# Means times slot weights as five split products, logits over 128 rows, in one LM-tower kernel

## Chip, core and metric

The kernel runs as one program on one core of a Trainium2 chip. The metric is the device time in microseconds of one execution of the whole program; the time before is the median of three runs, 1548.31 us (1547.55 to 1549.18).

## What is computed

A token encoding, an attention with random features and a two-level soft mixture of experts, over 32 sequences of 256 tokens with 192 features. The change lies in the expert part, in the inner slot embeddings and the inner logits:

```python
yn = _l2norm(slots) * scale * gamma2[None, None, :, None, :]
means = yn.reshape(b, G, E1, m, ns, d).mean(axis=4)
se2 = jnp.einsum('bGkmd,kdf->bGkmf', means, w_slot2)
se2 = _l2norm(se2_reordered) * scale
logits2 = jnp.einsum('bGksd,bGkemd->bGksem', yn, se2)
disp2 = jax.nn.softmax(logits2, axis=3)
comb2 = jax.nn.softmax(logits2.reshape(b, G, E1, S1, E2 * m), -1)
slots2 = jnp.einsum('bGksd,bGksem->bGkemd', yn, disp2)
u = jnp.einsum('bGkemd,kedh->bGkemh', slots2, w1) + b1
```

with 8 experts (E1), 16 slots (S1), 4 inner experts (E2), 64 groups of 64 tokens and d = 192. Sum and mean differ by a factor that the l2 norm takes out.

## The kernel before

The program has four parts: `encode`, `attend`, `experts`, `combine`. The first two end at about 600 us of the span and leave the normalised slots in HBM (`yn_d`). `experts` then works expert by expert, and every expert has a front (slots to logits to `slots2`) and a back (`up`, `down`, `back`: the hidden layers and the mixing). `combine` writes the output.

Each engine has its own program and walks the same lists of steps. `ALONE` is the front of expert 0 with nothing beside it. `BOTH` is the back of expert k with the front of expert k + 1 set between its steps (`FRONT_AT` says after which); it runs for k = 0 to 6. `LAST` is the back of expert 7. So seven fronts run beside a back and one runs alone. Within an engine the order is fixed, and a step waits on semaphores for the engines before it. SP issues the loads: `load_front` for slots (`yk`), slot weights (`ws`) and biases, `load_w1`, `load_w2`, and in `LAST` `load_late` for what `combine` needs.

The steps of a front, in the order of their dependences:

- `turn_slots` i (0 to 7): TensorE transposes two tiles of slots (L1391), ScalarE copies them to `ykT` (L1764). The 192 features are two chunks of 96.
- `means` r (0 to 3): VectorE sums four slots each (L1584) into `mT`.
- `inner` r: TensorE multiplies means by slot weights in fp32 (L1405), ScalarE takes squares with their sums (L1779), VectorE computes `var` (L1593), GpSimd the power -1/2 (L1875), VectorE the `scale` (L1601).
- `turn_inner` i (0 to 7): TensorE transposes the result (L1415), ScalarE copies the even ones to `seT` (L1786), VectorE the odd ones (L1609).
- `logits` q, `turn_logits`, `exp`, `sums`, `turn_disp`, `slots2` (L1426 to L1467): logits, both softmaxes and the mixed slots. ScalarE and VectorE split the mixed slots into a rounded and a remaining part (`sAh`, `sAl`, `sB`).

In the back `up` n has ten fp32r products of 512 columns (L1505 to L1509): w1 was split into `w1h` (ScalarE, L1760) and `w1l` (GpSimd, L1864). ScalarE's gelu (L1822) and VectorE's product (L1684) follow; `up` n may start when VectorE has done `up` n - 2. `down` is fp32 (L1525), `back` too (L1543).

In `BOTH` the list begins: up 0, up 1, turn_slots 0, up 2, turn_slots 1 and 2, up 3, turn_slots 3 and 4, up 4, turn_slots 5, down 0, turn_slots 6 and 7, up 5, inner 0. `double` is ScalarE's copy of the slots' last 64 columns behind themselves (L1772), so that `slots2` can read 128 columns from column 128.

## Time and profile before

| | |
|---|---|
| median of three runs | 1548.31 us |
| the profiled execution's own time | 1550.71 us |
| its span, first to last instruction | 1548.9 us |
| mean granted TensorE clock, share of full | 0.968 |
| TensorE busy | 1359.6 us (88%) |
| VectorE busy | 901.4 us (58%) |
| ScalarE busy | 700.7 us (45%) |
| GpSimd busy | 424.6 us (27%) |
| first `up` of expert 0, and of expert 7 | 670.5 us, 1399.4 us |

The profile's page gives for each engine the busy time and its share of the span; PE is TensorE, DVE VectorE, ACT ScalarE, POOL GpSimd, SPq the queue of SP that issues the DMAs. A busy engine is not an engine at its best rate, and a share over the whole span is an average over stages with different limits: the experts' loop (670 to 1399 us) is seven periods of 103.9 to 105.0 us, and the opening before it (605 to 670 us) is one front alone.

### The profile page before, as it was taken

The numbers are of one execution on the slowest core, as the hardware profiler recorded it, in microseconds if no ns is written. First come the engines' busy times: TensorE is split into PE (matmuls) and PEld (weight loads), VectorE is DVE, ScalarE is ACT, GpSimd is POOL, SyncE is SP. The second block draws the span as 40 slices with busy tenths as digits, with TensorE's granted clock in tenths as the row PEclk, the third lists the DMA queues.
The fourth block names the chain that finished last, engine by engine and source line by source line (L and its number), as shares of the span: only waits on it lengthen the run. The fifth ranks groups of instructions, "written<-read, shape, count | busy, mean of one in ns | idle before, by whom it ended". The sixth has DMA issues, their size and how long they took to land. (4 is left out here: it accounts for less than half of the span.)

```text
span 1548.9 us, 26798 instructions
## 1 busy us (share of the span) xinstructions
PE 1359.6 (88%) x9528; PEld 1086.0 (70%) x9528; DVE 901.4 (58%) x1847; ACT 700.7 (45%) x1480; POOL 424.6 (27%) x343
## 2 busy tenths in 40 slices
PE   4389999999889995789999999999999999999844
PEld 2266666666667773578878878888888788887633
DVE  7637767777766563755655546647456566473234
ACT  5366555565425542454543544535545445353100
POOL 3604334443442221222222232222222322221100
PEclk9999999999989995999999999999999999999977
DMA  2000000000003325032442522523526225336887
GB/s 39 0 1 22 22 21 12 22 22 22 22 23 127 115 110 189 14 98 82 125 126 72 166 74 81 168 79 90 152 71 174 76 80 157 81 91 189 249 275 259
DMA packets 150887, 146.95 MB, mean 95 GB/s; under 512 B 9553, under 2 KB 145842, under 8 KB 150802
## 3 DMA queue, kind: packets, MB, share of 16 engines
q1 hardware_dynamic: 146450, 139.53, 30.2%
q10 hardware_dynamic: 4352, 6.29, 1.1%
q8 instruction: 53, 0.87, 0.2%
q14 instruction: 32, 0.26, 0.1%
...
## 5 line engine op out<-in xcount | busy, mean ns | idle before, releaser
L1864 POOL TENSOR_TENSOR x_w1l<-x_w1r,x_w1h 128x1024 fp32r<-128x1024 f32 x64 | 151.9, 2373 | 375.7 <-ACT x_w1h L1760 375.7
L1822 ACT ACTIVATE x_gl<-pair,x_b1T 128x512 f32<-128x512 f32 x128 | 88.0, 687 | 252.4 <-PE pair L1509 251.4
L1684 DVE SCALAR_TENSOR_TENSOR x_av<-pair,x_b1T,x_gl 128x512 f32<-128x512 f32 x128 | 95.8, 750 | 160.9 <-ACT x_gl L1822 160.9
L1525 PE MATMUL pair<-x_w2r,x_av 128*128 128x192 f32 x1024 | 177.9, 327 | 6.9 <-DVE x_av L1684 6.3
L1525 PEld LDWEIGHTS pair<-x_w2r,x_av 128*128 128x128 f32 x1024 | 167.0, 190 | 15.1 <-DVE x_av L1684 8.0
L1505 PE MATMUL pair<-x_sAh,x_w1h 128*128 128x512 f32 x256 | 113.3, 442 | 9.9 <-POOL x_w1l L1864 7.0
L817 DVE RECIPROCAL a_rden<-a_den 96x512 f32<-96x512 f32 x32 | 107.0, 3343 | 2.7 <-ACT a_den L960 2.7
L1506 PE MATMUL pair<-x_sAl,x_w1h 128*128 128x512 f32 x256 | 101.1, 395 | 0.0
L1508 PE MATMUL pair<-x_sB,x_w1h 128*128 128x512 f32 x256 | 100.8, 394 | 0.0
L1507 PE MATMUL pair<-x_sAh,x_w1l 128*128 128x512 f32 x256 | 100.7, 393 | 0.0
L1509 PE MATMUL pair<-x_sB,x_w1l 128*128 128x512 f32 x256 | 100.4, 392 | 0.0
L1405 PE MATMUL pair<-arena 96*128 96x384 f32 x256 | 92.4, 505 | 2.7 <-DVE arena L1601 2.3
L598 PE MATMUL pair<-a_fs,rfs 64*128 64x512 f32 x192 | 53.3, 632 | 29.4 <-ACT a_fs L918 29.4
L1584 DVE TENSOR_REDUCE arena<-arena 96x128 f32<-96x512 f32 x64 | 66.7, 1082 | 17.2 <-ACT arena L1764 17.2
L1467 PE MATMUL pair<-arena 128*128 128x128 f32 x512 | 66.3, 278 | 7.4 <-ACT arena L1799 7.4
L1875 POOL TENSOR_TENSOR x_s_sr<-x_s_sv,half 128x4 f32<-128x4 f32 x32 | 32.2, 1007 | 147.5 <-DVE x_s_sv L1593 147.5
L1405 PEld LDWEIGHTS pair<-arena 96*128 96x128 f32 x256 | 48.2, 196 | 31.3 <-issue 5.6
L1467 PEld LDWEIGHTS pair<-arena 128*128 128x128 f32 x512 | 62.0, 191 | 10.6 <-ACT arena L1799 9.8
L1010 ACT ACTIVATE a_kp<-pair 128x193 f32<-128x193 f32 x128 | 40.4, 334 | 59.2 <-PE pair L745 59.2
L918 ACT ACTIVATE a_fs<-pair,cst 128x1024 f32<-128x1024 f32 x48 | 53.3, 1110 | 30.5 <-PE pair L589 30.5
L1760 ACT ACTIVATE x_w1h<-x_w1r 128x1024 fp32r<-128x1024 f32 x64 | 67.1, 1048 | 0.0
L1779 ACT ACTIVATE x_sqj<-pair 128x192 f32<-128x192 f32 x128 | 40.4, 331 | 56.9 <-PE pair L1405 56.9
...
## 6 DMA issues: line engine op xcount, KB each, us to landing
...
x_w1r<-in_L_ffn_w SPq DMA_DIRECT2D x128, 128.0 KB, 3.1
...
x_oS<-x_os SPq DMA_DIRECT2D x128, 96.0 KB, 2.2
...
```

What stands on the lines that cost most here:

```text
L817: v.reciprocal(rden[:, b, :], den[:, b, :]).then_inc(o_rcp, 1)
L1405: ins = mm(bank[inner_banks(k)[h]][:, 0:2 * D], mT[:, c, r * P:(r + 1) * P], ws[:, c, h * 2 * D:(h + 1) * 2 * D], start=c == 0, stop=c == 1)
L1467: ins = mm(bank[slots2_bank(k, i)][:, j * P:(j + 1) * P], yk[:, 4 * q + j, c * P:(c + 1) * P], dm[:, 4 * q + j, :], start=True, stop=True)
L1505: mm(out, wh[:, 0, c, cols], sAh[:, e, :], start=True, stop=False)
L1506: mm(out, wh[:, 0, c, cols], sAl[:, e, :], start=False, stop=False)
L1507: mm(out, wl[:, 0, c, cols], sAh[:, e, :], start=False, stop=False)
L1508: mm(out, wh[:, 1, c, cols], sB[:, e, :], start=False, stop=False)
L1509: ins = mm(out, wl[:, 1, c, cols], sB[:, e, :], start=False, stop=True)
L1525: ins = mm(out, av[:, (NHC * e + h) % (NHC + 2), cols], w2r[e % 2][:, h, :], start=h == 0, stop=h == NHC - 1)
L1684: v.scalar_tensor_tensor(av[:, n % (NHC + 2), :], bank[n % 2][:, :], b1T[:, c:c + 1], gl[n % 2][:, :], ALU.add, ALU.mult).then_inc(u_act, 1)
L1822: f_(gl[n % 2][:, :], bank[2 + n % 2][:, :], ACT.Gelu_apprx_tanh, bias=b1T[:, c:c + 1]).then_inc(u_gl, 1)
L1864: p.tensor_tensor(w1l[j % 2][:, :, :, :].rearrange("p a c n -> p (a c n)"), w1r[j % 2][:, :, :, :].rearrange("p a c n -> p (a c n)"), w1h[ ...
```

## The change

- **`inner` in split form.** Slot weights and means are each split into a rounded fp32r part and what remains: `wsh`, `wsl` for the weights of an expert, `mh`, `ml` for each of four groups of means. Each half of `inner` is five fp32r products of 384 columns (L1413 to L1417 of the new text), ten in a step, where four fp32 ones stood. The 192 features are now one chunk of 128 and one of 64, and the second holds rounded and remaining weights stacked in its 128 rows, so that two products do for it.
- **Who splits.** `split_ws` (ScalarE copies 1536 columns, GpSimd subtracts), `stack_ws` (ScalarE copies 64 rows of 768), `mean_hi` (ScalarE, 256 columns), `mean_lo` (GpSimd, 256 columns). `inner` now waits for `mean_lo` and for both parts of the weights.
- **128 rows.** Transposes of slots and of inner results take 128 columns per chunk (the second chunk of slots reads the doubled 64 columns, that of the inner results the columns 64 to 191), and logits products run over 128 rows. The 64 rows of the second chunk that must not count are zeroed once in `seT`.
- **Loads.** The slots' last 64 columns are loaded a second time (`double` is gone, and its wait in `slots2`); the slot weights are three loads and come between the two halves of the slots; they wait for `ws_lo` of the expert before. `late` is one semaphore instead of two.
- The scratch of the squares moved into the unused end of `dm`.

```diff
@@ load_front
             for h, tiles in enumerate((slice(0, half), slice(half, TE))):
                 sp.dma_start(yk[:, tiles, 0:D], src[:, tiles, :]).then_inc(s_yk[h], 16)
-            if exists(NR * (f - 1) + NR - 1):
-                sp.wait_ge(se_mm, 1)
-                sp.wait_ge(se_mm, NR * (f - 1) + NR)
-            sp.dma_start(ws[:, :, :], g["w_slot2"].rearrange("e (c p) n -> e p c n", c=2)[f]).then_inc(s_ws, 16)
+                sp.dma_start(yk[:, tiles, D:D + DB], src[:, tiles, P:D]).then_inc(s_yk[h], 16)
+                if h == 0:
+                    if exists(f - 1):
+                        sp.wait_ge(ws_lo, 1)
+                        sp.wait_ge(ws_lo, f)
+                    sp.dma_start(ws[:, 0, :], g["w_slot2"][f, 0:P, :]).then_inc(s_ws, 16)
+                    for r in two:
+                        sp.dma_start(ws[r * DB:(r + 1) * DB, 1, :], g["w_slot2"][f, P:D, :]).then_inc(s_ws, 16)
@@ inner on TensorE
             if r == 0:
-                pe.wait_ge(s_ws, 16 * f + 16)
+                pe.wait_ge(ws_hi, 2 * f + 2)
                 if k is not None:
                     pe.wait_ge(yT_ev, 8 * f + 8)
-            pe.wait_ge(mean, NR * f + r + 1)
+            pe.wait_ge(m_lo, NR * f + r + 1)
...
-                for c in two:
-                    ins = mm(bank[inner_banks(k)[h]][:, 0:2 * D], mT[:, c, r * P:(r + 1) * P], ws[:, c, h * 2 * D:(h + 1) * 2 * D],
-                             start=c == 0, stop=c == 1)
+                out, cols = bank[inner_banks(k)[h]][:, 0:2 * D], slice(h * 2 * D, (h + 1) * 2 * D)
+                mm(out, mh[r % 2][:, 0, :], wsh[:, 0, cols], start=True, stop=False)
+                mm(out, mh[r % 2][:, 0, :], wsl[:, 0, cols], start=False, stop=False)
+                mm(out, ml[r % 2][:, 0, :], wsh[:, 0, cols], start=False, stop=False)
+                mm(out, mh[r % 2][:, 1, :], wsh[:, 1, cols], start=False, stop=False)
+                ins = mm(out, ml[r % 2][:, 1, :], wsh[:, 1, cols], start=False, stop=True)
@@ turn_inner on TensorE (turn_slots likewise)
-                ins = tr(bank[turn_inner_bank(k)][0:F, e * P:(e + 1) * P], se[r % 2][:, e, c * F:(c + 1) * F], ident)
+                ins = tr(bank[turn_inner_bank(k)][:, e * P:(e + 1) * P], se[r % 2][:, e, c * DB:c * DB + P], ident)
@@ ScalarE
-        def double(f):
-            for h in two:
-                act.wait_ge(s_yk[h], 16 * f + 16)
-            f_(yk[:, :, D:D + DB], yk[:, :, P:D], ACT.Copy).then_inc(yk_dup, 1)
+        def split_ws(f):
+            act.wait_ge(s_ws, 48 * f + 48)
+            if exists(f - 1):
+                act.wait_ge(se_mm, NR * f)
+            f_(wsh[:, :, :], ws[:, :, :], ACT.Copy).then_inc(ws_hi, 1)
+
+        def stack_ws(f):
+            act.wait_ge(ws_lo, f + 1)
+            f_(wsh[DB:P, 1, :], wsl[DB:P, 1, :].bitcast(F32), ACT.Copy).then_inc(ws_hi, 1)
+
+        def mean_hi(f, r):
+            act.wait_ge(mean, NR * f + r + 1)
+            if exists(NR * f + r - 2):
+                act.wait_ge(se_mm, NR * f + r - 1)
+            f_(mh[r % 2][:, :, :], mT[:, :, r * P:(r + 1) * P], ACT.Copy).then_inc(m_hi, 1)
@@ GpSimd
+        def split_ws(f):
+            pool.wait_ge(ws_hi, 2 * f + 1)
+            p.tensor_tensor(wsl[:, :, :].rearrange("p c n -> p (c n)"), ws[:, :, :].rearrange("p c n -> p (c n)"),
+                            wsh[:, :, :].rearrange("p c n -> p (c n)").bitcast(F32), ALU.subtract).then_inc(ws_lo, 1)
+
+        def mean_lo(f, r):
+...
+            p.tensor_tensor(ml[r % 2][:, :, :], mT[:, :, cols], mh[r % 2][:, :, :].bitcast(F32), ALU.subtract).then_inc(m_lo, 1)
```

In `ALONE`, `split_ws` stands after turn_slots 1, `stack_ws` after turn_slots 2, and `mean_hi` and `mean_lo` where the list has `means`. In `BOTH`, `split_ws` stands behind up 0, `mean_hi` 0 and `stack_ws` behind turn_slots 3, `mean_hi` 1 behind turn_slots 5, and the pairs 2 and 3 behind inner 0 and inner 1.

The places on which the prediction rests, as the programs of the engines list them.

ScalarE, the opening of the expert phase (expert 0), before, from the first copy of turned slots to the squares of `inner` 2:

```order
L1764 ACTIVATE arena<-pair 96x2x256 x4
L1779 ACTIVATE x_sqj,x_s_ss<-pair 128x192 x4
L1764 ACTIVATE arena<-pair 96x2x256 x2
L1779 ACTIVATE x_sqj,x_s_ss<-pair 128x192 x4
L1786 ACTIVATE arena<-pair 96x512
L1764 ACTIVATE arena<-pair 96x2x256 x2
L1786 ACTIVATE arena<-pair 96x512
L1779 ACTIVATE x_sqj,x_s_ss<-pair 128x192 x4
```

The same stretch with the change:

```order
L1783 ACTIVATE x_wsh<-arena 128x1536
L1793 ACTIVATE x_mh<-arena 128x256
L1776 ACTIVATE arena<-pair 128x2x256
L1787 ACTIVATE x_wsh<-x_wsl 64x768
L1776 ACTIVATE arena<-pair 128x2x256
L1800 ACTIVATE arena,x_s_ss<-pair 128x192 x4
L1793 ACTIVATE x_mh<-arena 128x256
L1776 ACTIVATE arena<-pair 128x2x256 x2
L1800 ACTIVATE arena,x_s_ss<-pair 128x192 x4
L1807 ACTIVATE arena<-pair 128x512
L1793 ACTIVATE x_mh<-arena 128x256
L1776 ACTIVATE arena<-pair 128x2x256 x2
L1793 ACTIVATE x_mh<-arena 128x256
L1807 ACTIVATE arena<-pair 128x512
```

Two copies of turned slots stand ahead of its first row. The weights' split (L1783) and the first rounded means (L1793) now stand ahead of the third copy of turned slots, the stacking (L1787) ahead of the fourth, and the last rounded means ahead of the copy of `turn_inner` 2 (the last row), which followed the slots' copies directly.

ScalarE, the start of an expert in `BOTH`, before (gelu is L1822) and with the change (gelu is L1843):

```order
L1822 ACTIVATE x_gl<-pair,x_b1T 128x512 x2
L1764 ACTIVATE arena<-pair 96x2x256
L1822 ACTIVATE x_gl<-pair,x_b1T 128x512
L1760 ACTIVATE x_w1h<-x_w1r 128x1024
L1764 ACTIVATE arena<-pair 96x2x256 x2
L1822 ACTIVATE x_gl<-pair,x_b1T 128x512
L1764 ACTIVATE arena<-pair 96x2x256 x2
```

```order
L1843 ACTIVATE x_gl<-pair,x_b1T 128x512
L1783 ACTIVATE x_wsh<-arena 128x1536
L1843 ACTIVATE x_gl<-pair,x_b1T 128x512
L1776 ACTIVATE arena<-pair 128x2x256
L1843 ACTIVATE x_gl<-pair,x_b1T 128x512
L1772 ACTIVATE x_w1h<-x_w1r 128x1024
L1776 ACTIVATE arena<-pair 128x2x256 x2
L1843 ACTIVATE x_gl<-pair,x_b1T 128x512
L1776 ACTIVATE arena<-pair 128x2x256
L1793 ACTIVATE x_mh<-arena 128x256
L1787 ACTIVATE x_wsh<-x_wsl 64x768
```

The first gelu and the second are now parted by the weights' split; the first rounded means and the stacking follow the fourth copy of slots.

SP's loads of an expert's front in `BOTH`, before and with the change:

```order
L1268 DMA arena<-yn_d 128x8x192 x2
L1272 DMA arena<-in_L_ffn_w_slot 96x2x768
L1278 DMA x_b1r<-in_L_ffn_b 32x128
```

```order
L1272 DMA arena<-yn_d 128x8x192
L1273 DMA arena<-yn_d 128x8x64
L1278 DMA arena<-in_L_ffn_w_slot 128x768
L1280 DMA arena<-in_L_ffn_w_slot 64x768 x2
L1272 DMA arena<-yn_d 128x8x192
L1273 DMA arena<-yn_d 128x8x64
L1286 DMA x_b1r<-in_L_ffn_b 32x128
```

The weights stood behind both halves of the slots; they now stand between them, in three loads, and each half of the slots has a second load of 64 columns. For expert 0 the halves are 4 and 12 tiles.

## Rows read from the trace of the kernel before

**Rows 1.** windows of two stretches: busy us of each engine, clock, DMA
```profile
core 0: us, PE busy (x) PEld busy (x) DVE busy (x) ACT busy (x) POOL busy (x), PEclk, DMA share, GB/s
605.00:670.00 65.00, 48.29 (x273) 36.29 (x273) 39.57 (x66) 27.64 (x70) 12.86 (x10) 0.87 0.28 82
...
1000.00:1100.00 100.00, 97.92 (x575) 84.86 (x573) 56.56 (x95) 47.38 (x95) 27.00 (x16) 1.00 0.38 110
```

**Rows 2.** TensorE in order of time, one `inner` step in the loop (start us, us)
```profile
901.07 2.74 PE L1405 MATMUL pair<-arena 96*128 96x384 f32 x8
903.65 2.77 PE L1525 MATMUL pair<-x_w2r,x_av 128*128 128x192 f32 x16
```

**Rows 3.** TensorE in order of time, fp32r products, then transposes of 96 and 128 columns
```profile
1040.10 0.39 PE L1506 MATMUL pair<-x_sAl,x_w1h 128*128 128x512 f32 x1
...
1041.94 0.39 PE L1509 MATMUL pair<-x_sB,x_w1l 128*128 128x512 f32 x1
1042.17 0.60 PE L1415 MATMUL pair<-cst,arena 128*96 128x128 f32 x4
1042.60 0.60 PE L1435 MATMUL pair<-cst,x_lm 128*128 128x128 f32 x4
1043.04 1.95 PE L1426 MATMUL pair<-arena 96*128 96x128 f32 x16
```

**Rows 4.** in order of time, the chain behind `inner` step 1 of an expert
```profile
1017.29 1.01 POOL L1875 TENSOR_TENSOR x_s_sr<-x_s_sv,half 128x4 f32<-128x4 f32 x1 [0.57 <-DVE x_s_sv L1593]
...
1020.87 0.61 PE L1415 MATMUL pair<-cst,arena 128*96 128x128 f32 x4 [0.21 <-DVE arena L1609]
```

**Rows 5.** in order of time, the first up steps of an expert
```profile
987.82 0.69 ACT L1822 ACTIVATE x_gl<-pair,x_b1T 128x512 f32<-128x512 f32 x1
...
989.46 0.50 PE L1505 MATMUL pair<-x_sAh,x_w1h 128*128 128x512 f32 x1 [0.40 <-DVE x_av L1684]
...
992.68 0.47 PE L1505 MATMUL pair<-x_sAh,x_w1h 128*128 128x512 f32 x1
...
993.80 2.39 POOL L1864 TENSOR_TENSOR x_w1l<-x_w1r,x_w1h 128x1024 fp32r<-128x1024 f32 x1 [14.76 <-ACT x_w1h L1760]
...
996.32 0.49 PE L1505 MATMUL pair<-x_sAh,x_w1h 128*128 128x512 f32 x1 [0.22 <-POOL x_w1l L1864]
```

**Rows 6.** loads for the next expert, in order of time; then the page's DMA issues
```profile
977.28 1.00 SPq L1268 DMA_DIRECT2D arena<-yn_d  x2
...
978.53 1.99 SPq L1272 DMA_DIRECT2D arena<-in_L_ffn_w_slot  x1
...
arena<-in_L_ffn_w_slot SPq DMA_DIRECT2D x8, 576.0 KB, 8.9
```

**Rows 7.** TensorE in order of time, opening of the expert phase
```profile
605.92 1.94 PE L1391 MATMUL pair<-cst,arena 128*96 128x128 f32 x8 [11.29 <-DMA arena<-yn_d]
...
609.86 1.94 PE L1391 MATMUL pair<-cst,arena 128*96 128x128 f32 x8 [2.00 <-DMA arena<-yn_d]
...
612.22 5.49 PE L1405 MATMUL pair<-arena 96*128 96x384 f32 x8 [0.42 <-DMA arena<-in_L_ffn_w_slot]
...
621.59 4.51 PE L1405 MATMUL pair<-arena 96*128 96x384 f32 x8 [2.29 <-DVE arena L1601]
```

**Rows 8.** in order of time, opening, the copies of `turn_inner` 2 and 3
```profile
632.39 0.59 ACT L1786 ACTIVATE arena<-pair 96x512 f32<-96x512 f32 x1 [2.12 <-PE pair L1415]
...
633.70 2.02 DVE L1584 TENSOR_REDUCE arena<-arena 96x128 f32<-96x512 f32 x2
...
635.64 0.68 DVE L1609 COPY arena<-pair 96x512 f32<-96x512 f32 x1
```

**Rows 9.** the page's groups for the w1 split, and one shorter GpSimd product
```profile
L1864 POOL TENSOR_TENSOR x_w1l<-x_w1r,x_w1h 128x1024 fp32r<-128x1024 f32 x64 | 151.9, 2373 | 375.7 <-ACT x_w1h L1760 375.7
...
L1760 ACT ACTIVATE x_w1h<-x_w1r 128x1024 fp32r<-128x1024 f32 x64 | 67.1, 1048 | 0.0
...
642.79 1.04 POOL L1879 TENSOR_TENSOR x_exd<-x_exd,x_rzi 128x512 f32<-128x512 f32 x1 [3.99 <-DVE x_rzi L1655]
```

More of the change, by code:

```diff
@@ L119, in build @@
         arena = sb("arena", [P, ARENA])
-        late = [sem("late_h2"), sem("late_combT")]
+        late = sem("late")
         with ExitStack() as c2:
@@ L1131 @@
 ALONE = [
-    ("turn_slots", 0), ("turn_slots", 1), ("means", 0), ("turn_slots", 2), ("turn_slots", 3), ("inner", 0), ("means", 1),
+    ("turn_slots", 0), ("turn_slots", 1), ("split_ws", 0), ("means", 0), ("turn_slots", 2), ("stack_ws", 0), ("turn_slots", 3), ("inner", 0), ("means", 1),
     ("turn_slots", 4), ("var", 0), ("turn_slots", 5), ("scale", 0), ("inner", 1), ("turn_inner", 0), ("means", 2),
     ("turn_inner", 1), ("var", 1), ("scale", 1), ("turn_slots", 6), ("turn_slots", 7), ("logits", 0), ("means", 3),
-    ("turn_inner", 2), ("inner", 2), ("turn_inner", 3), ("turn_logits", 0), ("exp", 0), ("var", 2), ("double", 0),
+    ("turn_inner", 2), ("inner", 2), ("turn_inner", 3), ("turn_logits", 0), ("exp", 0), ("var", 2),
     ("scale", 2), ("logits", 1), ("turn_inner", 4), ("inner", 3), ("sums", 0), ("turn_inner", 5), ("turn_logits", 1),
@@ L1173, in experts @@
     yk = front(P, 1, TE, D + DB)[:, 0]
-    ykT = front(F, 1, 2, TE * P)[:, 0]
-    mT = front(F, 1, 2, ROWS)[:, 0]
-    ws = front(F, 1, 2, E2 * D)[:, 0]
-    sqj = sb("sqj2", [P, E2, D])
+    ykT = front(P, 1, 2, TE * P)[:, 0]
+    mT = front(P, 1, 2, ROWS)[:, 0]
+    ws = front(P, 1, 2, E2 * D)[:, 0]
+    wsh, wsl = (sb(n, [P, 2, E2 * D], F32R) for n in ("wsh", "wsl"))
+    mh = [sb(f"mh{i}", [P, 2, P], F32R) for i in two]
+    ml = [sb(f"ml{i}", [P, 2, P], F32R) for i in two]
     s_ss = sb("s_ss", [P, E2])
@@ L1181, in experts @@
     se = [front(P, 1, E2, D)[:, 0] for i in two]
-    seT = front(F, 2, TE, P)
+    seT = front(P, 2, TE, P)
     lm = [sb(f"lm{i}", [P, 4, P]) for i in two]
@@ L1218, in experts @@
     yT_mm, yT_ev, mean = sem("yT_mm"), sem("yT_ev"), sem("mean")
+    ws_hi, ws_lo, m_hi, m_lo = sem("ws_hi"), sem("ws_lo"), sem("mean_hi"), sem("mean_lo")
     se_mm, se_sq, se_v, se_r, se_n = (sem(n) for n in ("se_mm", "se_sq", "se_v", "se_r", "se_n"))
@@ L1827, in run @@
                     turn_slots(f, k, i)
-                elif name == "double":
-                    double(f)
+                    if i in (3, 5) and k is not None:
+                        mean_hi(f, i // 2 - 1)
+                    if i == 3 and k is not None:
+                        stack_ws(f)
+                elif name == "means":
+                    mean_hi(f, i)
+                elif name == "split_ws":
+                    split_ws(f)
+                elif name == "stack_ws":
+                    stack_ws(f)
                 elif name == "split":
@@ L1833, in run @@
                     inner(f, k, i)
+                    if i < 2 and k is not None:
+                        mean_hi(f, i + 2)
                 elif name == "turn_inner":
@@ L1848, in run @@
                     up(k, i)
+                    if i == 0 and f is not None:
+                        split_ws(f)
                     if i % 2 == 0 and i > 0:
@@ L1875, in run @@
                     p.tensor_tensor(s_sr[:, :], s_sv[:, :], half[:, 0:E2], ALU.pow).then_inc(se_r, 1)
+                    if n < 2 and k is not None:
+                        mean_lo(f, n + 2)
                 elif name == "sums":
@@ L1880, in run @@
                                     ALU.mult).then_inc(e_n, 1)
+                elif name == "means":
+                    mean_lo(f, n)
+                elif name == "split_ws":
+                    split_ws(f)
+                elif name == "turn_slots" and k is not None:
+                    if n in (3, 5):
+                        mean_lo(f, n // 2 - 1)
                 elif name == "split":
@@ L1886, in run @@
                 elif name == "up":
+                    if n == 0 and f is not None:
+                        split_ws(f)
                     if n % 2 == 0 and n > 0:
@@ L1920, in _ @@
         pe.wait_ge(c_rz, 1)
-        pe.wait_ge(g["late"][1], 16 * NP)
+        pe.wait_ge(g["late"], 32 * NP)
         for n in range(NP):
```

34 lines of the change are left out of this document (19 added, 15 removed).

## Prediction

> **What bounds the kernel now.** I read four views in this order: busy time by stretch, then TensorE in order of time inside one expert, then the helpers that feed it, and last the opening of the expert phase. In the steady stretch TensorE is busy 97.92 of 100 us at full clock while the vector engine is at 56.56, ScalarE at 47.38 and GpSimd at 27.00 [rows 1]; whatever shortens TensorE's list there shortens the run. The opening is different. From 605 to 670 us TensorE is busy only 48.29 of 65 us at a mean clock of 0.87 [rows 1]; there expert 0 has its front steps alone, each waits for another engine, and a step's latency counts. The change touches both, with opposite signs.
>
> **TensorE in the loop: the gain.** Each expert has four `inner` steps (means times slot weights), of four fp32 products with 384 columns each. One step runs from 901.07 to the next work at 903.65 [rows 2], 2.58 us. The change makes ten fp32r products with 384 columns of it. The trace has fp32r products only with 512 columns: eight of them start from 1040.10 to 1041.94 [rows 3], 0.230 us apart. At 2.4 GHz 512 columns at one a cycle are 0.213 us, so 17 ns are on top; the fp32 rows (eight records of 384 columns, 0.3225 us each from the 2.58) are two cycles a column and nothing on top. For 384 columns I take 0.160 + 0.017 = 0.177 us, a step of 1.77 us, a gain of 0.81. Ends: 0.160 (nothing on top, 1.60 us) and 0.230 (no cheaper than 512 columns, 2.30 us). Weight loads do not set it: four transposes with 128-column loads take 0.44 us, 0.11 each [rows 3]. The Trainium skill (TensorE: Matmul & The Clock Gate, "Back-to-back issue gap") gives columns over 2.4 plus about 2.5 ns for a warm product; by that, a step would be 1.63 us and the run 4 us shorter than I forecast, but the rows here show 17 ns on top and not 2.5, so the sum goes by the rows.
>
> Seven experts (1 to 7) have their front inside this TensorE-bound stretch: 28 steps x 0.81 = **22.7 us gained** (27.4 and 7.8 at the ends).
>
> **TensorE, the widened parts: nothing.** The transposes of slots and inner results now take 128 columns where they took 96. Four with 96 take 1042.17 to 1042.60, four with 128 take 1042.60 to 1043.04 [rows 3]: 0.43 and 0.44. A logits product keeps its 128 columns and only has more rows, and no row of this kernel shows rows to cost time. ScalarE's and VectorE's copies grow in partitions, not in elements of one. Cost taken 0, at most 64 transposes x 0.0025 = 0.16 us an expert.
>
> **New helper work in the loop.** Prices by length: a ScalarE copy of 512 is 0.59 us [rows 8], of 1024 1.048 [rows 9]; so about 0.36 for 256, 0.82 for 768, 1.50 for 1536. GpSimd's subtraction of 1024 is 2.373, a product of 512 is 1.04 [rows 9]; so about 0.4 for 256 and 3.7 for 1536. Per expert ScalarE gets 1.50 (`split_ws`), 0.82 (`stack_ws`), 4 x 0.36 (`mean_hi`), and loses the copy of 1024 (`double`, about 1.05): +2.7 us. GpSimd gets 3.7 + 4 x 0.4 = +5.3. Both have room [rows 1], so only places count:
>
> - `split_ws` stands on ScalarE behind the first gelu, which ends at 987.82 + 0.69 = 988.5 [rows 5]. The second gelu, which follows straight on now, moves to 990.0. VectorE's product of it is wanted by the fourth up step. The third runs from 989.46, the fourth from 992.68 [rows 5]; gelu and product (0.69 + 0.75) end at 991.5. Hidden, with 1.2 us left.
> - GpSimd's half ends at 990.0 + 3.7 = 993.7. Its next piece is the w1 subtraction, which starts at 993.8 (the fifth up step at 996.32 waits 0.22 for it [rows 5]). Hidden, by 0.1 us: if it is late, that wait grows one for one.
> - `mean_hi`, `mean_lo` and `stack_ws` for the first step are done some 6 us before the first `inner`. The third and fourth pairs stand behind the squares and the power of the steps before. Hidden.
> - The wait that does grow: `turn_inner` 2 waits 0.21 us at 1020.87 for the copy that stands behind `scale` of step 1 [rows 4]. The chain is squares, power, scale. TensorE now comes there 0.81 us earlier, and so does the chain, but its power can't start before GpSimd ends the w1 subtraction ahead of it, and GpSimd is idle for only 0.57 us between the two [rows 4], so it can move by 0.57 only. 0.81 - 0.57 = 0.24, about 0.26 with the hand-overs, x7 = **1.8 us lost**.
>
> **Loads in the loop.** Each expert's slots get a second load of their last 64 columns in rows of 256 bytes, and the slot weights are three loads of 768 KB in all instead of 576. They now go after the first half of the slots. Before, 768 + 768 + 576 KB landed at 978.53 + 8.9, 10.15 us after the first issue at 977.28 [rows 6]. Now 768 + 256 + 768 KB must land before `split_ws`: 8.6 us at that rate, 10.9 if a row of 256 bytes costs as much as one of 768 (then 256 counts as 768). It is wanted after 11.2 us (988.5) and may come after 12.4 unpunished. Hidden. SP issues five instructions where it issued two and the stores of the last expert's result queue behind; their buffers are wanted over 10 us later. `late` as one count makes the last stage wait for both kinds of late loads, which are issued in turn; the o2 loads behind them end later. Nothing.
>
> **The opening: a loss.** Here nothing covers. Second-half slots are waited for at 609.86 and the weights at 612.22 [rows 7].
> 1. The weights and both extra slot loads now stand ahead of the second half's landing: 128 + 768 + 384 KB = 1.31 MB more. 1152 KB landed between 605.92 and 609.86 [rows 7], about 299 GB/s: +4.4 us, or +7.9 with 256-byte rows priced as 768. I take +5.2: transposes at 615.1.
> 2. `stack_ws` stands on ScalarE behind the copy of the first of them: 615.1 + 0.97 + 0.59 + 0.82, so `inner` 0 starts at about 617.5 (+5.3). TensorE runs at the lower of its two clock levels here, 1.2 GHz (the eight records take 5.49 us, not 2.74 [rows 2, 7]); at that level the new step is 3.5. End: +3.5.
> 3. `inner` 1 waits for power and scale; the power now queues behind `mean_lo` 1 (0.36 + 0.4 + hand-overs): +0.8. It starts near 625.9 against 621.59, and takes 1.8 to 3.5 by the clock where 4.4 were needed: end +1.7 to +3.4, taken 2.5.
> 4. `mean_hi` 3 stands on ScalarE ahead of the copy of `turn_inner` 2, which ran at 632.39. It must wait for VectorE's sums, 633.70 + 2.02 = 635.7 [rows 8]. So that copy ends 635.7 + 0.36 + 0.59 = 636.7, the transposes come after it, and VectorE's copy of them starts near 637.3, not 635.64: +1.7. VectorE is nearly full from there on, so shorter products win nothing back.
>
> With 0.3 for small hand-overs: **+4.5 us**, between +2 and +9.
>
> **Sum.** The profiled execution took 1550.71 us (span 1548.9); 1550.71 - 22.7 + 1.8 + 4.5 = 1534.3. It stands 2.4 above the median of 1548.31, so for the median 1531.9, given as 1532.
>
> **Rivals.**
> - **The products don't shrink with their columns** (0.230 each): gain 7.8, less 1.8 and 4.5, 1546.8. For: 17 ns of the 0.230 are unexplained. Against: fp32 products here scale by column exactly. Chance 0.06.
> - **The opening costs more, or a chain hides part of the gain.** If the clock stays at its lower level for some 10 us longer, or the loop's `inner` chain gives up another 0.4 us an expert: +5 to +8, 1538 to 1540. Chance 0.16.
> - **The slot weights land late in the loop: slower.** `split_ws` waits on ScalarE with two gelus, the slot copies and a w1 split behind it. From 12.4 us after the first issue each further us costs TensorE one, seven times. At 2.4 us over that (14.8) the gain of 16.4 is gone; at 15.3 the run is 1552. It takes rows of 256 bytes that cost over twice as much as rows of 768. The Trainium skill (DMA: Bandwidth & Descriptors, "Why small descriptors are slow (HBM only)") has them slower per byte, by 27% for 256 bytes. By that the weights land after 8.9 us, in time, and the opening's first item would be +4.9 and not +5.2; no row here shows a 256-byte load. Chance 0.05.
> - **Nothing hinders:** nothing on top of 0.160, opening +2: 1548.31 - 27.4 + 1.8 + 2 = 1524.7. Chance 0.1.
> - My forecast, 1528 to 1536: 0.63.
>
> **Range.** 1525 to 1543 leaves out the first and third rival and the tails. About 0.2% (3 us) is what a measurement of this kernel can tell from no change. Faster by more than that: 0.88; within it, mostly the first rival: 0.06; slower: 0.06.
>
> **What would show it.** Right: ten fp32r products about 0.177 us apart and an expert period near 100.9 us instead of 103.9; the wait before `turn_inner` 2 near 0.5 us; no TensorE wait for ScalarE or w1 above 0.5 us in the first four up steps; the first up step of expert 0 at about 675 instead of 670.5. Wrong: products 0.23 apart, `split_ws` waiting for a DMA in the loop, or an opening that moved by less than 2 or more than 9 us.

## The result: faster, by less than forecast

| | before | after |
|---|---|---|
| median, us | 1547.94 (1544.26 to 1549.69, 6 runs) | 1539.73 (1531.69 to 1540.55, 6 runs) |
| ratio to before | | 0.9936 [0.9912, 0.9961] |
| the profiled execution / its span, us | 1550.71 / 1548.9 | 1535.27 / 1533.2 |
| first load of the expert phase, us of the span | 602.4 | 598.5 |
| from there to the first `up` of expert 0 | 68.1 | 74.3 |
| the seven periods of the loop, together | 728.9 | 710.4 |
| behind the first `up` of expert 7 | 149.5 | 149.8 |

The ratio is a gain of 9.9 us of 1548.31 (6.0 to 13.6). The forecast of 1532 was a gain of 16.4: outside that interval on the low side, inside the range given. The same code run again in another series (e1_again, below) gave 0.9919, 12.5 us. In the two profiled executions the loop gives 18.5 us and the opening takes 6.2, 12.3 together. Another 3.8 us of the profiled difference lies ahead of the expert phase, in code that both kernels share; those are no part of the change: in the profiles of kernels with it the first load stands anywhere from 598.2 to 602.5 us. In that part the granted clock differs from execution to execution: 0.89 in the stretch 400 to 480 us of the profile before, 0.96 in that of after and 0.91 in that of e1_again.

### The profile page after: what moved, and what is told of

Read it like the earlier page. It is cut to its first block and busy times, and to the rows that moved or that the text cites. A ratio compares the mean times of both kernels' runs of the same rounds, so it can differ in the third digit from the quotient of the medians.

```text
span 1533.2 us, 27185 instructions
## 1 busy us (share of the span) xinstructions
PE 1328.6 (87%) x9592; PEld 1094.6 (71%) x9592; DVE 911.0 (59%) x1848; ACT 723.5 (47%) x1520; POOL 476.8 (31%) x383
## 5 line engine op out<-in xcount | busy, mean ns | idle before, releaser
L1843 ACT ACTIVATE x_gl<-pair,x_b1T 128x512 f32<-128x512 f32 x128 | 88.0, 688 | 235.4 <-PE pair L1518 235.2
L817 DVE RECIPROCAL a_rden<-a_den 96x512 f32<-96x512 f32 x32 | 107.0, 3344 | 2.7 <-ACT a_den L960 2.7
L1515 PE MATMUL pair<-x_sAl,x_w1h 128*128 128x512 f32 x256 | 101.2, 395 | 0.0
L1516 PE MATMUL pair<-x_sAh,x_w1l 128*128 128x512 f32 x256 | 101.2, 395 | 0.0
L1517 PE MATMUL pair<-x_sB,x_w1h 128*128 128x512 f32 x256 | 101.1, 395 | 0.0
L1596 DVE TENSOR_REDUCE arena<-arena 128x128 f32<-128x512 f32 x64 | 67.6, 1104 | 23.0 <-ACT arena L1776 23.0
L1926 POOL TENSOR_TENSOR x_exd<-x_exd,x_rzi 128x512 f32<-128x512 f32 x32 | 33.3, 1041 | 113.9 <-DVE x_rzi L1667 113.9
L1090 POOL TENSOR_TENSOR a_sr<-a_ssq,half 128x4 f32<-128x4 f32 x32 | 32.3, 1008 | 112.6 <-ACT a_kp L1010 112.6
L745 PE MATMUL pair<-a_xn,a_dT 32*128 32x193 f32 x512 | 60.6, 354 | 5.2 <-DVE a_qp L893 2.4
L931 ACT ACTIVATE a_kp<-pair 128x1024 f32<-128x1024 f32 x48 | 49.0, 1022 | 33.2 <-PE pair L612 31.8
```

The lines of the kernel that those rows point to most:

```text
L817: v.reciprocal(rden[:, b, :], den[:, b, :]).then_inc(o_rcp, 1)
L1515: mm(out, wh[:, 0, c, cols], sAl[:, e, :], start=False, stop=False)
L1516: mm(out, wl[:, 0, c, cols], sAh[:, e, :], start=False, stop=False)
L1517: mm(out, wh[:, 1, c, cols], sB[:, e, :], start=False, stop=False)
L1596: ins = v.reduce_sum(mT[:, c, r * P:(r + 1) * P].rearrange("p (m q) -> p m q", q=2 * GQ), ykT[:, c, 512 * r:512 * (r + 1)].rearrange("p (m ...
L1843: f_(gl[n % 2][:, :], bank[2 + n % 2][:, :], ACT.Gelu_apprx_tanh, bias=b1T[:, c:c + 1]).then_inc(u_gl, 1)
```

## The profile after

Windows of the kernel after, columns as in [rows 1]:

```profile
core 0: us, PE busy (x) PEld busy (x) DVE busy (x) ACT busy (x) POOL busy (x), PEclk, DMA share, GB/s
600.00:612.00 12.00, 1.97 (x8) 1.57 (x8) 2.96 (x4) 2.98 (x4) 3.29 (x1) 0.50 1.04 268
612.00:640.00 28.00, 20.16 (x97) 17.79 (x98) 13.17 (x20) 10.74 (x38) 4.97 (x7) 0.74 0.23 68
640.00:675.00 35.00, 26.53 (x183) 22.90 (x182) 24.87 (x44) 18.87 (x36) 10.85 (x8) 0.94 0.21 61
980.00:1080.00 100.00, 97.25 (x597) 88.25 (x596) 60.21 (x97) 51.48 (x101) 33.67 (x21) 1.00 0.42 119
```

In the loop TensorE is still busy 97 of 100 us; ScalarE and GpSimd took on work (47.38 to 51.48, 27.00 to 33.67) and neither became the bound. In the opening TensorE does 1.97 us of work in the first twelve: it waits for loads.

TensorE in order of time, one `inner` step in the loop, the answer to [rows 2, 3]:

```profile
1000.13 0.33 PE L1413 MATMUL pair<-x_wsh,x_mh 128*128 128x384 f32 x1
1000.30 0.33 PE L1414 MATMUL pair<-x_wsl,x_mh 128*128 128x384 f32 x1
1000.48 0.33 PE L1415 MATMUL pair<-x_wsh,x_ml 128*128 128x384 f32 x1
...
1001.69 0.34 PE L1417 MATMUL pair<-x_wsh,x_ml 128*128 128x384 f32 x1
1001.86 0.81 PE L1534 MATMUL pair<-x_w2r,x_av 128*128 128x192 f32 x4
```

Read the starts and not the durations, which overlap: ten products from 1000.13 to 1001.86, 0.173 us apart, 1.73 us a step. At 2.4 GHz 384 columns are 0.160 us, so 13 ns are on top.

The chain behind step 1, the answer to [rows 4], in order of time:

```profile
1008.70 2.41 POOL L1897 TENSOR_TENSOR x_w1l<-x_w1r,x_w1h 128x1024 fp32r<-128x1024 f32 x1 [3.28 <-ACT x_w1h L1772]
...
1011.22 1.01 POOL L1920 TENSOR_TENSOR x_s_sr<-x_s_sv,half 128x4 f32<-128x4 f32 x1
...
1014.92 0.63 PE L1426 MATMUL pair<-cst,arena 128*128 128x128 f32 x4 [0.70 <-DVE arena L1621]
```

The power now follows the w1 subtraction with no idle time between the two, and TensorE waits 0.70 us where it waited 0.21.

Slot weights in the loop, the answer to [rows 5, 6]:

```profile
972.45 0.38 SPq L1272 DMA_DIRECT2D arena<-yn_d  x1
...
983.58 1.47 ACT L1783 ACTIVATE x_wsh<-arena 128x1536 fp32r<-128x1536 f32 x1
...
985.13 3.52 POOL L1903 TENSOR_TENSOR x_wsl<-arena,x_wsh 128x1536 fp32r<-128x1536 f32 x1 [10.96 <-ACT x_wsh L1783]
...
988.97 2.41 POOL L1897 TENSOR_TENSOR x_w1l<-x_w1r,x_w1h 128x1024 fp32r<-128x1024 f32 x1 [0.33 <-ACT x_w1h L1772]
...
991.51 0.49 PE L1514 MATMUL pair<-x_sAh,x_w1h 128*128 128x512 f32 x1 [0.26 <-POOL x_w1l L1897]
```

The split starts 11.1 us after the first load and waits for nothing. GpSimd's half ends at 988.65 and its next piece follows after 0.33 us of idle. TensorE's wait in the fifth `up` step is 0.26, against 0.22 before.

TensorE in the opening, the answer to [rows 7]:

```profile
602.54 1.97 PE L1399 MATMUL pair<-cst,arena 128*128 128x128 f32 x8 [11.73 <-DMA arena<-yn_d]
612.01 1.97 PE L1399 MATMUL pair<-cst,arena 128*128 128x128 f32 x8 [7.50 <-DMA arena<-yn_d]
614.68 0.69 PE L1413 MATMUL pair<-x_wsh,x_mh 128*128 128x384 f32 x1 [0.70 <-ACT x_wsh L1787]
...
623.04 0.41 PE L1413 MATMUL pair<-x_wsh,x_mh 128*128 128x384 f32 x1 [3.09 <-DVE arena L1613]
```

and the copies, the answer to [rows 8]:

```profile
633.77 2.03 DVE L1596 TENSOR_REDUCE arena<-arena 128x128 f32<-128x512 f32 x2
635.84 0.42 ACT L1793 ACTIVATE x_mh<-arena 128x256 fp32r<-128x256 f32 x1 [5.55 <-DVE arena L1596]
636.16 0.58 ACT L1807 ACTIVATE arena<-pair 128x512 f32<-128x512 f32 x1
...
637.64 0.69 DVE L1621 COPY arena<-pair 64x512 f32<-64x512 f32 x1 [1.84 <-PE pair L1426]
```

The two expert phases begin 3.8 us apart, so times in the opening are compared from the first load on: the second half's transposes at 13.5 us (7.5 before), `inner` 0 at 16.1 (9.9), `inner` 1 at 24.5 (19.2), `inner` 2 at 33.7 (29.8), the copy of `turn_inner` 3 at 39.1 (33.3), the first `up` at 74.3 (68.1).

## The experiments

Ratios are to the kernel before, from the same series. Opening and period are read from each profile in the same way: from the first load of the expert phase to the first `up` of expert 0, and from there to the same step of the next expert in the steady experts 2 to 6.

| kernel | edit | median, us | ratio | opening | period |
|---|---|---|---|---|---|
| before | | 1547.94 | | 68.1 | 103.9 |
| after | | 1539.73 | 0.9936 [0.9912, 0.9961] | 74.3 | 101.1 |
| e1_again | none | 1536.28 | 0.9919 [0.9901, 0.9937] | 74.4 | 101.15 |
| e2_fp32 | products in fp32, 128 and 64 rows | 1585.16 | 1.0225 [1.0207, 1.0243] | 82.6 | 107.0 |
| e9_fp32_128 | products in fp32, 128 and 128 rows | 1561.04 | 1.0064 [1.0039, 1.0089] | 77.9 | 104.0 |
| e3_swap | `inner` 2 ahead of `turn_inner` 2 | 1534.13 | 0.9890 [0.9872, 0.9909] | 76.2 | 100.5 |
| e7_before_swap | the same in the kernel before | 1547.76 | 0.9999 [0.9985, 1.0014] | 68.1 | 103.5 |
| e4_means3 | opening, `means` 3 behind a copy | 1541.41 | 0.9936 [0.9915, 0.9956] | 75.2 | 101.1 |
| e8_ws_last | slot weights behind all slots | 1552.25 | 1.0027 [1.0006, 1.0048] | 75.6 | 102.8 |
| e5_open | expert 0's front in fp32, 128 and 64 rows | 1538.5 | 0.9944 [0.9921, 0.9966] | 75.5 | 101.2 |
| e6_open_swap | e5_open with e3_swap | 1535.94 | 0.9927 [0.9906, 0.9948] | 75.2 | 100.6 |
| e10_open128 | e5_open with 128 and 128 rows | 1531.25 | 0.9868 [0.9849, 0.9888] | 65.9 | 101.3 |
| e11_open128_swap | e10_open128 with e3_swap | 1527.44 | 0.9841 [0.9820, 0.9862] | 65.5 | 100.6 |

### e1_again: how far the same code differs

> The changed kernel as it is, traced once more. Theory: the change is worth a period of 101.1 us instead of 103.9 in the loop and about 6 us lost in the opening, so some 11 to 13 us in all; the rest of the 15.4 us between the first two profiled executions is TensorE's clock in the shared parts before 600 us, and differs from run to run by 3 to 5 us. Then the period is again 101.1 (within 0.2), the time from the first load issue of the expert phase to the first up step is 73 to 76 us, and the first load issue itself may move anywhere between 597 and 604 us. Rival: the time before 600 us belongs to the change (another layout of the memory) and is again at 598.5.

Opening and period repeat within 0.1 us, and the ratio is 0.9919 beside 0.9936: intervals that overlap. Both are above the forecast's 0.9894. The opening repeats less well than this one pair says: e3_swap and e8_ws_last below leave expert 0's front as it is, and have 76.2 and 75.6 us, at a granted clock of 0.68 from 612 to 640 us where both profiles of the kernel after have 0.74. So by these four profiles the change costs the opening 6.2 to 8.0 us (the kernel before and e7_before_swap, which has its opening, both have 68.1).

### e2_fp32 and e9_fp32_128: are the shorter products the gain?

```diff
-                mm(out, mh[r % 2][:, 0, :], wsh[:, 0, cols], start=True, stop=False)
-                mm(out, mh[r % 2][:, 0, :], wsl[:, 0, cols], start=False, stop=False)
-                mm(out, ml[r % 2][:, 0, :], wsh[:, 0, cols], start=False, stop=False)
-                mm(out, mh[r % 2][:, 1, :], wsh[:, 1, cols], start=False, stop=False)
-                ins = mm(out, ml[r % 2][:, 1, :], wsh[:, 1, cols], start=False, stop=True)
+                mm(out, mT[:, 0, r * P:(r + 1) * P], ws[:, 0, cols], start=True, stop=False)
+                ins = mm(out, mT[0:DB, 1, r * P:(r + 1) * P], ws[0:DB, 1, cols], start=False, stop=True)
```

The splits are still made, but not read. The next weights and sums, which waited for the last reader among the splits, now wait for the products.

> The ten fp32r products of an inner step are four fp32 ones again; loads, splits and waits stay, the splits' results are not used. Theory (TensorE's list sets the loop): a period goes up by 4 x (2.58 - 1.74) = 3.4 us, less about 0.4 that the wait before turn_inner 2 gives back, to 104.0; the opening gets 1 to 5 us longer, since inner 0 and 1 run at the lower clock. Whole run about 1560, 12 us slower than the kernel before, the price of the rest of the change. Rival (the helper chain or the loads set the loop): the period stays within 0.5 us of 101.1, or goes beyond 105 because the splits cost TensorE time too.

Measured: a period of 107.0 and not 104.0. The expectation missed by 3 us an expert, and the trace shows where, in order of time on TensorE:

```profile
1131.95 0.81 PE L1413 MATMUL pair<-arena 128*128 128x384 f32 x2
1132.69 0.91 PE L1414 MATMUL pair<-arena 64*128 64x384 f32 x2
1133.53 0.91 PE L1413 MATMUL pair<-arena 128*128 128x384 f32 x2
1134.37 0.91 PE L1414 MATMUL pair<-arena 64*128 64x384 f32 x2
1135.21 2.06 PE L1531 MATMUL pair<-x_w2r,x_av 128*128 128x192 f32 x11
```

A step takes 3.26 us (1131.95 to 1135.21) where the same columns took 2.58 with 96 rows throughout [rows 2]. A pair of records takes 0.84 and not 0.65, but for the first (0.74). So products of 128 and of 64 rows in turn might cost something at each change. e9_fp32_128 makes the second product 128 rows as well:

```diff
-                ins = mm(out, mT[0:DB, 1, r * P:(r + 1) * P], ws[0:DB, 1, cols], start=False, stop=True)
+                ins = mm(out, mT[:, 1, r * P:(r + 1) * P], ws[:, 1, cols], start=False, stop=True)
```

The last 64 columns then count twice in these products, so the kernel's values are not those of the reference; it is read for its time alone.

> e2_fp32 with its second product over 128 rows as the first, so that all four fp32 products of an inner step have one shape; the rows are there, since the last 64 columns are held twice, and with them the last 64 columns count twice in the inner products (timing only). e2_fp32 had periods of 107.0 us where 104.0 was expected, and its products of 128 and 64 rows in turn started 0.41 us apart at each change of shape and 0.32 within one. Theory (the change between 128 and 64 rows costs about 0.09 us, eight to a step, 3 us an expert): all records 0.32 us apart, step 2.58 us, period 104.0 us, loop about 728, ratio near 1.006. Rival (fp32 products behind the split work are dear for another reason): records and period as in e2_fp32, 107.0, ratio 1.022.

```profile
1134.70 0.81 PE L1413 MATMUL pair<-arena 128*128 128x384 f32 x2
1135.35 0.81 PE L1414 MATMUL pair<-arena 128*128 128x384 f32 x2
...
1137.28 2.76 PE L1531 MATMUL pair<-x_w2r,x_av 128*128 128x192 f32 x16
```

2.58 us a step, period 104.0, ratio 1.0064: as expected. Twice the rows in half of the products cost less when all have one shape. Here is the clean reading of the change's gain: with all its other work in place, fp32 products give a period of 104.0 and split products one of 101.1. The widened transposes, the logits over 128 rows and the helpers together cost TensorE 0.1 us an expert beside the kernel before (104.0 against 103.9).

### e3_swap and e7_before_swap: the wait of 0.70 us

```diff
-    10: [("turn_inner", 2), ("inner", 2)],
+    10: [("inner", 2), ("turn_inner", 2)],
```

> Changed kernel, but inner 2 stands ahead of turn_inner 2 in the list, so 1.74 us of products cover the wait for VectorE's copy. Theory: the 0.70 us wait before turn_inner 2 goes in all seven experts, the period is 100.4, the run 4.9 us shorter than e1_again (about 3 to 5 after new small waits). Rival: the wait moves on, to turn_inner 3 or to inner 3, whose chain now starts later behind it, and the period stays at 101.1.

> The kernel before with inner 2 placed ahead of turn_inner 2 in the loop. Theory (the wait there is 0.21 us in the kernel before and grew to 0.70 only with the change): period 103.7 instead of 103.9, run 1.4 us shorter, ratio 0.999. Rival (the place was worth as much before the change): period 103.3, ratio 0.997.

TensorE's groups of `turn_inner` over one period, of the kernel after and of e3_swap; the last column is idle time before them:

```profile
L1426 PE MATMUL pair<-cst,arena 128*128 128x128 f32 x32 | 4.8, 273 | 0.7 <-DVE arena L1621 0.7
```

```profile
L1426 PE MATMUL pair<-cst,arena 128*128 128x128 f32 x32 | 4.8, 273 | 0.1
```

The wait is gone and the period falls by 0.6. The ratio, 0.9890 [0.9872, 0.9909], is lower than e1_again's 0.9919 [0.9901, 0.9937] by about what was expected, but the intervals overlap, so it is the periods that show the gain. In the kernel before, the same edit takes away the wait of 0.21 and the period falls by 0.4, between what the two theories expected; 0.2 of that no view gives a place to, and the medians show no difference (0.9999). So the place was worth something before, and more after: the share of it that came with the change is 0.2 us an expert by the periods and 0.5 by the waits.

### e4_means3: ScalarE's order in the opening

```diff
                 elif name == "means":
-                    mean_hi(f, i)
+                    if i < 3:
+                        mean_hi(f, i)
...
                     turn_inner(f, k, i)
+                    if k is None and i == 2:
+                        mean_hi(f, 3)
```

> Changed kernel, but in the opening ScalarE rounds the means of step 3 behind the copy of turn_inner 2, not ahead of it. Theory: the TensorE wait of 2.6 us before turn_inner 3 goes, VectorE starts that copy 1.7 us earlier and the opening is 1.5 to 2 us shorter. Rival: VectorE's sums, which it does either way, set what follows, or the clock falls again; the opening changes by less than 0.5 us.

Opening 75.2, ratio 0.9936: no gain shows, as the four profiles with the opening unchanged have 74.3 to 76.2. Locally the edit did what it should. From `inner` 2 to `inner` 3 it is 8.8 us, against 10.3 in the kernel after, 10.1 in e1_again, 11.1 in e3_swap and 10.8 in e8_ws_last (8.2 before). But `inner` 2 itself came 1.3 us later than in the kernel after, ahead of the edit's place, and the part behind `inner` 3 took 31.5 us against 30.3. The clock differs in just these parts:

```profile
612.00:640.00 28.00, 18.40 (x90) 17.20 (x90) 9.79 (x15) 9.66 (x29) 7.54 (x6) 0.64 0.38 105
640.00:675.00 35.00, 25.59 (x173) 22.75 (x171) 28.35 (x50) 17.41 (x41) 11.57 (x9) 0.90 0.07 17
```

0.64 and 0.90 where the kernel after has 0.74 and 0.94. So item 4 is shown as a local delay of 1.3 us or more (up to 2.3 by e3_swap, whose `inner` 2 came as late as here); that it lengthens the opening is not.

### e8_ws_last: what a late slot weight costs

```diff
-                if h == 0:
+                if h == (0 if isinstance(f, int) and f == 0 else 1):
```

> The kernel after with the slot weights of experts 1 to 7 loaded behind both halves of the slots, so that they land about 12.7 us after the first issue instead of 9.6; split_ws stands on ScalarE at 11.1. Theory of the prediction (ScalarE's side goes unpunished to 12.4, but GpSimd's half, which ends 0.33 us before its next piece is due, moves one for one): period 101.1 + 1.2 = about 102.3 us, ratio 0.998, TensorE's wait for the w1 split in the fifth up step grows from 0.25 to about 1.5. Rival (the helpers have more room than their order shows and catch up): period 101.1 to 101.4, ratio 0.993.

Slower than the kernel before: period 102.8, ratio 1.0027. In the steady periods the split starts 12.8 to 14.0 us after the first load, where it starts at 11.1 in most of the kernel after, and a period takes 102.3 to 103.4. The one with 12.8 (first load issued at 982.03) took 102.3, just what was expected; in order of time:

```profile
994.84 1.49 ACT L1783 ACTIVATE x_wsh<-arena 128x1536 fp32r<-128x1536 f32 x1 [1.56 <-DMA arena<-in_L_ffn_w_slot]
...
996.40 3.50 POOL L1903 TENSOR_TENSOR x_wsl<-arena,x_wsh 128x1536 fp32r<-128x1536 f32 x1 [12.66 <-ACT x_wsh L1783]
...
998.00 0.75 DVE L1696 SCALAR_TENSOR_TENSOR x_av<-pair,x_b1T,x_gl 128x512 f32<-128x512 f32 x1 [0.32 <-ACT x_gl L1843]
...
999.86 2.39 POOL L1897 TENSOR_TENSOR x_w1l<-x_w1r,x_w1h 128x1024 fp32r<-128x1024 f32 x1
...
1001.54 0.74 DVE L1696 SCALAR_TENSOR_TENSOR x_av<-pair,x_b1T,x_gl 128x512 f32<-128x512 f32 x1
...
1002.37 0.49 PE L1514 MATMUL pair<-x_sAh,x_w1h 128*128 128x512 f32 x1 [1.07 <-DVE x_av L1696]
```

The last row is `up` 4, and its releaser is easily misread. The profile names VectorE's product, because that of `up` 3 ended last before it, at 1002.28. But by its waits `up` 4 needs only the product of `up` 2, done at 998.75, and the third part of w1, which GpSimd finishes at 999.86 + 2.39 = 1002.25. It is w1 that it waits for, 1.07 us where the kernel after waits 0.26. GpSimd has no idle time between its two pieces, where the kernel after has 0.33. In every steady period of both kernels `up` 4 starts 0.13 to 0.14 us behind the end of that subtraction, and what a period costs more is what this start moves: 1.2 of 1.3 us here, 2.3 of 2.3 in the longest period. The theory of the expectation held.

This is the third rival of the prediction at work. Against the steady periods of the kernel after the loss is 1.7 us an expert on average; the first period, 106.6 against 101.9, loses another 4.7. Together the loop gives up 13.6 us, and the whole gain is gone.

### e5_open, e6_open_swap, e10_open128, e11_open128_swap: the opening

e5_open gives expert 0 the old order of loads, with the second load of 64 columns behind them, and fp32 products of 128 and 64 rows, without splits; experts 1 to 7 stay as in the kernel after.

```diff
+            if first:
+                for h, tiles in enumerate((slice(0, half), slice(half, TE))):
+                    sp.dma_start(yk[:, tiles, 0:D], src[:, tiles, :]).then_inc(s_yk[h], 16)
+                sp.dma_start(ws[:, 0, :], g["w_slot2"][f, 0:P, :]).then_inc(s_ws, 16)
+                sp.dma_start(ws[DB:P, 1, :], g["w_slot2"][f, P:D, :]).then_inc(s_ws, 16)
+                sp.dma_start(yk[:, :, D:D + DB], src[:, :, P:D]).then_inc(s_b1, 16)
...
+                if k is None:
+                    mm(out, mT[:, 0, r * P:(r + 1) * P], ws[:, 0, cols], start=True, stop=False)
+                    ins = mm(out, mT[DB:P, 1, r * P:(r + 1) * P], ws[DB:P, 1, cols], start=False, stop=True)
+                    continue
```

> The kernel after with expert 0's front as it was before the change: fp32 products of inner results (the second half of the means with 64 rows), no splits, the slot weights and the 64-column second load behind both halves of the slots. Experts 1 to 7 are as in the kernel after. Theory (the loads ahead of the second half of the slots cost the opening its 6 us): second-half slots are waited for until about 7.5 us after the first load instead of 13.5, the first up step of expert 0 comes 68.4 us after the first load instead of 74.4, the loop's periods stay at 101.1, and the run is 6 us shorter than the kernel after, ratio to the kernel before about 0.989. Rival (most of it is TensorE's lower clock and the helper chain, and the short products win time back there): opening 71 to 73 us, ratio 0.991 to 0.993.

> The edits of e5_open and e3_swap together, as the version meant to beat both kernels. If they add up: opening about 68.4 us, period 100.5 us, ratio to the kernel before about 0.986 (1526 us beside 1548). If the saved wait in the loop comes back elsewhere, period 101.1 and a ratio as e5_open.

The loads did what was expected: second-half slots at 7.1 us, `inner` 0 at 9.5 instead of 16.1. Yet the first `up` came at 75.5, later than in the kernel after, and e6_open_swap had the same (75.2, with the period of 100.6 that it should have). The theory, as it stood, fell: 6.7 us of earlier start were lost again by `inner` 2. (No run moves the loads alone; these four take the loads back together with the splits and the split products.) TensorE of e5_open in order of time:

```profile
607.64 1.65 PE L1427 MATMUL pair<-arena 128*128 128x384 f32 x2 [0.42 <-DMA arena<-in_L_ffn_w_slot]
609.21 1.65 PE L1428 MATMUL pair<-arena 64*128 64x384 f32 x2
...
617.90 1.62 PE L1427 MATMUL pair<-arena 128*128 128x384 f32 x2 [1.99 <-DVE arena L1634]
...
628.86 3.39 PE L1454 MATMUL pair<-arena 128*128 128x128 f32 x16
```

A pair of records starts 1.57 us after the one before; that is 1.2 GHz, with the cost of the change of shape on top. The granted clock stayed at 0.50, 1.2 GHz, until about 632 us. In the kernel before it rose at about 619, just behind `inner` 0, and stayed up from 626 on. Counted from the first load, TensorE is at its upper level from 34 us on in e5_open and from 17 us before, with 3 us of the lower level in between. e10_open128 has the same loads and makes the products one shape, with zeros in the weights' first 64 rows:

```diff
+        v.memset(ws[0:DB, 1, :], 0.0)
...
-                    ins = mm(out, mT[DB:P, 1, r * P:(r + 1) * P], ws[DB:P, 1, cols], start=False, stop=True)
+                    ins = mm(out, mT[:, 1, r * P:(r + 1) * P], ws[:, 1, cols], start=False, stop=True)
```

> e5_open with the second fp32 product of expert 0's inner steps over 128 rows, the first 64 rows of the weights set to zero. e5_open brought the first inner step 6.7 us forward and lost all of it by the first up step (75.5 us behind the first load): its granted clock stayed at 0.50 until 631 us, where the kernel before, with four equal 96-row products, had it rise at 619. Theory (the loads are worth their 6 us; the products of 128 and 64 rows in turn, slower themselves, keep the clock at its lower level): the clock rises near 619 to 622, opening 68.5 us, ratio 0.989. Rival (the rise comes late for another reason, chance of the stretch or the widened work around): the clock rises past 628, opening 73 to 75, ratio 0.992 to 0.994.

> e10_open128 with the order of e3_swap in the loop. If both hold: opening 68.5 us, period 100.5 us, ratio about 0.986, the fastest of all here. If the clock rises late as in e5_open: opening 75, ratio 0.990.

```profile
611.66 1.65 PE L1428 MATMUL pair<-arena 128*128 128x384 f32 x2 [0.22 <-DMA arena<-in_L_ffn_w_slot]
613.10 1.48 PE L1429 MATMUL pair<-arena 128*128 128x384 f32 x2
614.38 1.34 PE L1428 MATMUL pair<-arena 128*128 128x384 f32 x2
615.55 0.81 PE L1429 MATMUL pair<-arena 128*128 128x384 f32 x2
```

The clock rises within `inner` 0, at about 615 us (13 us behind the first load), and stays up until 666. The first `up` comes at 65.9 us, 9.6 earlier than in e5_open and 2.2 earlier than in the kernel before. That is also 2.6 earlier than expected, with the clock up sooner than the 619 to 622 us of the theory. Not all of the 9.6 is the clock: a step of alternating products is also slower at an equal clock, 6.30 us in e5_open's `inner` 0 against 5.28 before (both at 1.2 GHz) and 3.26 against 2.58 at 2.4 GHz. An estimate from these for the four steps is 3.4 us at most; 6 us or more are left for the clock. From 612 to 640 us the granted clock is 0.94 here, 0.65 in e5_open, 0.81 before:

```profile
612.00:640.00 28.00, 20.93 (x104) 14.53 (x104) 16.85 (x28) 9.02 (x34) 3.02 (x3) 0.94 0.31 87
```

```profile
612.00:640.00 28.00, 23.93 (x87) 14.85 (x86) 11.36 (x19) 8.58 (x32) 3.02 (x3) 0.65 0.16 50
```

All pairs that differ in this shape alone (and a clearing of the weights' rows) say the same: e5_open and e6_open_swap are at 0.65 and 0.62, e10_open128 and e11_open128_swap at 0.94 and 0.95, and of e2_fp32 and e9_fp32_128 the same window reads

```profile
612.00:640.00 28.00, 21.98 (x57) 12.24 (x58) 7.04 (x11) 8.12 (x26) 5.85 (x6) 0.50 0.27 82
```

```profile
612.00:640.00 28.00, 17.42 (x72) 11.81 (x73) 8.70 (x14) 8.76 (x28) 7.53 (x6) 0.76 0.37 103
```

That the shape decides is shown by these six profiles; why it does is not. The two shapes were also run in different series, on different chips. The kernel before, measured in each, speaks against that as the cause (1549.95 and 1549.03 us beside the alternating shape, 1550.83 beside the equal one), and so does e7_before_swap: it ran in the series of e5_open, and with equal products of 96 rows had 0.84.

e11_open128_swap adds the swap and is the fastest of all, 0.9841 [0.9820, 0.9862], 12 to 15 us below the kernel after by the ratios (0.9919 and 0.9936).

## Why the prediction came out as it did

- **The gain of the products: right, and a little larger.** 0.173 us apart against 0.177 taken, a step of 1.73 against 1.77, so 0.85 us saved a step, 23.8 in all. By the rule of the Trainium skill (TensorE: Matmul & The Clock Gate, "Back-to-back issue gap"), columns over 2.4 plus about 2.5 ns, which the page gives as the gap of a product by itself, the step would be 1.63 us; the trace has 13 ns on top and not 2.5.
- **Widened transposes, 128 rows, helpers, loads in the loop: right.** 0.1 us an expert in all (e9_fp32_128), no TensorE wait for ScalarE or w1 above 0.5 us in the first `up` steps, and weights in time. (By its own rate the prediction's later landing in the loop is 11.1 us and not 10.9: 2304 KB where 2112 took 10.15.) The hidden margin on GpSimd was 0.33 us, not 0.1. The page DMA: Bandwidth & Descriptors of the Trainium skill ("Why small descriptors are slow (HBM only)") counts 11 cycles for 256 bytes, 3 of them overhead (its 27%). By the same count for 768 bytes, 27 cycles, short rows are 22% slower per byte than those beside them, and the opening's first item would be +4.8, an estimate (+4.9 with the prediction's 27%). Measured were +6.0, with more in it than rows of 256 bytes, and no run took the short rows apart from the added bytes.
- **The wait before `turn_inner` 2: right mechanism, too small.** 0.70 us against 0.5: 0.49 more than before and not 0.26, 3.4 us over seven experts and not 1.8. Read from the two chains: TensorE comes there 0.80 us earlier behind the start of the w1 subtraction, but the power only 0.43 (it starts 2.52 us behind that start and not 2.95, where the prediction took all of the 0.57), and from the power to the transposes it is 3.70 us and not 3.58 [rows 4]. 0.21 + 0.80 - 0.43 + 0.12 is the 0.70. e3_swap takes it away. The row from which the prediction's side of this is counted, of the kernel before:

```profile
1014.34 2.38 POOL L1864 TENSOR_TENSOR x_w1l<-x_w1r,x_w1h 128x1024 fp32r<-128x1024 f32 x1 [3.97 <-ACT x_w1h L1760]
```

- **The loop in all:** 20.9 us predicted, 18.5 in the profile (19.2 in e1_again). The steady periods saved 2.8 us each and not 3.0. The second period (k = 1) saved only 1.4, and this the prediction did not have: TensorE idles 1.5 us ahead of a `back` step, put down to issue, where before it was 0.4, in the first pass of the loop's code. This differs from execution to execution: the same code in e1_again idles 0.8 there and saves 2.3, e10_open128 idles 0.3. So how much of it comes with the change stays open. One group of the kernel after over that period:

```profile
L1552 PE MATMUL pair<-x_oS,x_cmT 128*128 128x192 f32 x32 | 5.9, 329 | 1.5 <-issue 1.5
```

- **The opening: the step that failed in size.** +6.2 and not +4.5, inside its ends of +2 and +9. Item 1 (the loads) measured +6.0 against +5.2; item 2 brought `inner` 0 to +6.3 against +5.3; item 3, taken as +2.5 by the end of `inner` 1, was +3.8, since seven of the ten products of that step ran at 1.2 GHz (0.32 us apart); it then stayed at +3.9 until `inner` 2. Item 4 measured +1.9 against +1.7 by the copy of `turn_inner` 3. In e3_swap and e8_ws_last, with the same opening, the whole was +8.0 and +7.5. The first `up` stands at 672.9 us in the span, where the prediction said about 675, only because the expert phase began 3.8 us earlier; that is luck.
- **What stood under all of it** was the clock. The prediction took the times of [rows 7] as they were, with a rise of the clock at some time in `inner` 1. e5_open and e10_open128 show how much hangs on that rise: with equal loads the opening is 75.5 or 65.9 us, and of the 9.6 between them 6 or more are the clock, as much as item 1, the largest of the sum.
- **`late` as one count: nothing**, as said; behind the first `up` of expert 7 it is 149.8 us against 149.5, and 148.0 to 153.4 in the experiments that leave this part alone.
- **The third rival** is real, and nearer than the prediction had it. It let the weights come up to 12.4 us after the first load unpunished, by ScalarE's room, and beside that had GpSimd's half hidden by 0.1 us, with a wait that grows one for one. The second is what binds in e8_ws_last: the price starts about 0.4 us behind the 11.1 at which the split stands now, so a period in which it starts at 12.8 costs 1.2 us and not 0.4.

By these sizes the sum is 1550.7 - 18.5 + 6.2 = 1538.4 for the profiled execution, 1536.0 for the median: 0.9921, inside both intervals.
